# Attention with 256-query blocks, three score slots, and the product with V turned round

## What was changed

Blocks have 256 queries. A score tile now holds two key tiles x 256 queries x two heads, 1024 columns as before, in one of three slots; there are six `PT` buffers. In the product with V the exponentials are stationary and V with its ones moves, so queries lie on partitions and each query's sum is in column 64 beside its output. One PSUM bank (6) collects a block; VectorE inverts the sums and multiplies out of PSUM. TensorE transposes the normalized output of two heads for 1024 queries at a time (`atr`), and the result is stored as before. Fill has one bank (7) during attention, and four matmuls per group (`PER`), a group being two tiles, until its list is empty; the order in a group is scores, values, fill. The weights of the second feed-forward matmul are loaded every second group where it was every third step.

```diff
-QB = 512
+QB = 256
+NPT = 6
+PER = 4
...
+            if open_key is not None:
+                here += [("mm", open_key, dc + c) for c in range(PER)]
...
+            if at == 1:
+                free = [x for x in free if x[0] == 7]
...
-        pS = es.enter_context(nc.psum_tensor("pS", [128, 2, 1024], F32))
-        pO = es.enter_context(nc.psum_tensor("pO", [128, 2, 512], F32))
-        pF = es.enter_context(nc.psum_tensor("pF", [128, 2, 512], F32))
+        ps = es.enter_context(nc.psum_tensor("ps", [128, 8, 512], F32))
...
+            def attention_transposes(key):
+                h = key[1]
+                f = fill_bank(key)
+                pt = ps[:, f, :].bitcast(BF16)
+                e.wait_ge(s_norm, 4 * h + 4)
+                for i in range(8):
+                    ins = pe.transpose(pt[:, i * 128:(i + 1) * 128], att[:, h % 2, i, :], identb[:])
+                ins.then_inc(s_fill, 1)
...
+            def scores(t):
+                g, m = divmod(t, 2 * PAIR)
+                qb, j = divmod(m, 8)
+                r, sl = g % 3, 2 * (t % 3)
                 q = slice(qb * QB, (qb + 1) * QB)
...
+                if t >= 3:
+                    e.wait_ge(s_exp, t - 2)
                 for i in range(2):
                     kt = 2 * j + i
...
+                    k = slice(kt * 128, (kt + 1) * 128)
+                    for a in range(2):
+                        h = slice(64 * a, 64 * a + 64)
+                        ins = pe.matmul(ps[:, sl + a, i * QB:(i + 1) * QB], kp[h, r, k], qp[h, r, q],
+                                        start=True, stop=True, skip_group_check=True)
+                ins.then_inc(s_qk, 1)
...
+            def values(t):
...
+                if j == 0 and t > 0:
+                    e.wait_ge(s_norm, t // 8)
                 for i in range(2):
                     kt = 2 * j + i
...
-                    for a in range(2):
-                        ins = pe.matmul(pO[0:65, a, :], vt[nb][:, kt, (h + a) * 65:(h + a + 1) * 65],
-                                        PT[:, t % 4, a * 512:(a + 1) * 512], start=(kt == 0), stop=(kt == NKT - 1),
-                                        skip_group_check=True)
-                    ins.then_inc(s_pv, 1)
+                    for qt in range(2):
+                        for a in range(2):
+                            c = 65 * (2 * qt + a)
+                            ins = pe.matmul(ps[:, 6, c:c + 65], PT[:, t % NPT, a, i, qt * 128:(qt + 1) * 128],
+                                            vt[nb][:, kt, (h + a) * 65:(h + a + 1) * 65],
+                                            start=(kt == 0 and qt == 0 and a == 0),
+                                            stop=(kt == NKT - 1), skip_group_check=True)
+                ins.then_inc(s_pv, 1)
...
+            for n in range(NGRP):
+                scores(2 * n)
+                scores(2 * n + 1)
+                if n > 0:
+                    values(2 * n - 2)
+                    values(2 * n - 1)
                 for u in P.fill[n]:
                     unit(u)
...
             def block_out(m):
...
-                ve.tensor_copy(ue[0:65, m % 2, 0, :], pO[0:65, 0, :])
-                ve.tensor_copy(ue[0:65, m % 2, 1, :], pO[0:65, 1, :]).then_inc(s_ue, 1)
+                h, i = divmod(m, 4)
+                sums = ps[:, 6, 0:260].rearrange("q (c j) -> q c j", j=65)
+                e.wait_ge(s_pv, 8 * (m + 1))
+                ve.reciprocal(rc[:, m % 2, :], sums[:, :, 64]).then_inc(s_rc, 1)
...
+                ve.tensor_tensor(att[:, h % 2, 2 * i:2 * i + 2, :].rearrange("q t (a d) -> q (t a) d", d=64),
+                                 sums[:, :, 0:64], rc[:, m % 2, :].unsqueeze(2).broadcast_to([128, 4, 64]),
+                                 ALU.mult).then_inc(s_norm, 1)
```

More of the change, by code:

```diff
@@ L35 @@
 PAIR = 32
-NSTEP = NG * PAIR
+NGRP = NG * PAIR
+NTILE = 2 * NGRP
 NBLK = NG * NQB
+NHALF = 2 * NG
+NPT = 6
+PER = 4
 NK = NB * NHP
@@ L72, in __init__ @@
     def __init__(self):
-        self.pre = [[] for _ in range(NSTEP + 16)]
-        self.fill = [[] for _ in range(NSTEP)]
+        self.fill = [[] for _ in range(NGRP)]
         self.head = []
@@ L77, in __init__ @@
         self.make_head()
-        self.make_steps()
+        self.make_groups()
         self.make_ffn()
@@ L105, in qk, with proj @@
     def qk(self, g):
+        first = max(PAIR * (g - 2) + 1, 0)
         out = []
         for kind in ("k", "q"):
[L108 to L111, removed]
+            out += [(first, ("mm8", (kind, g, tb))) for tb in range(4)]
+            out.append((first, ("gn", ("gn", g, 1 if kind == "k" else 0))))
         return out
     def v(self, s, nb, tts):
[L115 to L133, removed]
+        first = 8 * PAIR + 1 if (s, nb) == (1, 1) else 0
+        return [(first, ("mm8", ("v", s, nb, tt))) for tt in tts]
+    def proj(self, tts):
+        return [(0, ("mm8", ("pj", 0, tt, nb))) for tt in tts for nb in range(2)]
     def ln2(self, b):
@@ L143, in ln2 @@
         return out
[L145 to L180, removed]
+    def make_groups(self):
+        main = []
         for g in range(1, 5):
-            one += self.qk(g) + self.v(0, 1, range(4 * g - 4, 4 * g))
+            main += self.qk(g) + self.v(0, 1, range(4 * g - 4, 4 * g))
@@ L183, in make_steps @@
         for g in range(5, 8):
[L184 to L188, removed]
-        for g in range(9, 13):
-            two += self.qk(g) + self.v(1, 1, range(4 * g - 36, 4 * g - 32))
-        two += self.qk(13) + self.qk(14) + [("pl", 0, tt) for tt in range(2)] + self.qk(15)
-        two.append(("soon", 9, ("over",)))
@@ L193, in make_steps @@
-        self.spread(8 * PAIR, NG * PAIR - 4, two + self.proj(0))
-        self.spread(14 * PAIR + 8, NG * PAIR - 2, self.ln2(0) + self.ln2(1))
+            main += self.qk(g)
+        main += self.v(1, 0, range(16)) + self.qk(8)
+        for g in range(9, 13):
+            main += self.qk(g) + self.v(1, 1, range(4 * g - 36, 4 * g - 32))
+        main += self.qk(13) + self.proj(range(0, 2)) + self.qk(14) + self.proj(range(2, 4)) + self.qk(15)
+        main += self.proj(range(4, 16))
+        due = [(16 * h + 18, ("atr", ("at", h))) for h in range(NHALF - 1)]
@@ new lines, in make_groups @@
+        side = [[] for _ in range(NGRP + 64)]
+        for gi in range(4):
+            at = 16 + PAIR * gi
+            side[at].append(("xl1", gi))
+            for i in range(4):
+                side[at + 4 + 2 * i].append(("st1", 4 * gi + i))
+            side[at + 13].append(("rs1", gi))
+            for i in range(4):
+                side[at + 15 + 4 * i].append(("ap1", 4 * gi + i))
+                due.append((at + 16 + 4 * i, ("tr", ("t", 16 + 4 * gi + i))))
+        side[9 * PAIR] += [("pl", 0, 0), ("pl", 0, 1)]
@@ new lines, in make_groups @@
+        due.sort(key=lambda d: d[0])
+        normed = 0
+        open_key, dc = None, 0
+        for i in range(NGRP):
+            here = self.fill[i]
+            if open_key is None:
+                if due and due[0][0] <= i:
+                    here.append(due.pop(0)[1])
+                elif main and main[0][0] <= i:
+                    u = main.pop(0)[1]
+                    if u[0] == "mm8":
+                        open_key, dc = u[1], 0
+                    else:
+                        here.append(u)
+                        if u[1][2] == 0:
+                            due.append((i + 2, ("gd", ("gd", u[1][1]))))
+            if open_key is not None:
+                here += [("mm", open_key, dc + c) for c in range(PER)]
+                dc += PER
+                if dc == NDC:
+                    key, open_key = open_key, None
+                    if key[:3] == ("q", 15, 3):
+                        side[i + 6].append(("over",))
+                    if key[0] == "pj" and key[3] == 1:
+                        if key[2] + 2 < NTT:
+                            here.append(("pl", 0, key[2] + 2))
+                        if key[2] in (3, 7):
+                            b = key[2] // 4
+                            at = normed = max(i + 3, normed)
+                            side[at].append(("rs2", b))
+                            for j in range(4 * b, 4 * b + 4):
+                                side[at].append(("xl2", j))
+                                side[at + 4].append(("ap2", j))
+                                due.append((at + 5, ("tr", ("t", 32 + j))))
+                                at += 5
+                            normed = at
+            due.sort(key=lambda d: d[0])
+            here += side[i]
@@ L196, in make_ffn @@
+        assert not main and not due and open_key is None and not any(side[NGRP:]), (main, due, side[NGRP:])
     def make_ffn(self):
+        self.ffn[1].append(("atr", ("at", NHALF - 1)))
         for b in range(1, NB - 1):
@@ L220, in number @@
             load(("x0", tt), tt)
[L221 to L228, removed]
-        for at, step in enumerate(steps):
+        steps = [self.head, *self.fill, *self.ffn]
```

(148 more changed lines are left out.)

97 lines of the change are left out of this document (23 added, 74 removed).

## What the kernel has to compute

```python
x = x + attn(layernorm(x))
x = x + ffn(layernorm(x))

def attn(x):
    qkv = x @ w_qkv + b_qkv                      # q, k, v: [b, 16 heads, 2048, 64]
    attn = softmax(einsum('bhqd,bhkd->bhqk', q, k) * 64 ** -0.5)
    out = einsum('bhqk,bhkd->bhqd', attn, v)
    return out.reshape(b, 2048, 1024) @ w_proj + b_proj

def ffn(x):
    h = fix8(x @ w1 + b1)                        # fix8: round to multiples of 1/256
    return fix8(fix8(pwl_gelu(h)) @ w2 + b2)
```

## The kernel as it stood

| | |
|---|---|
| time, median of 3 runs | 2509.54 us (2504.42 to 2652.88) |
| profiled execution | 2509.24 us, span of its slowest core 2506.4 us |
| TensorE busy | 2253.5 us (90%), 10896 matmuls |
| ScalarE busy | 1576.4 us (63%) |
| VectorE busy | 1349.2 us (54%) |
| idle before the exponentials | 253.4 us, 246.8 of it for scores on TensorE |
| granted TensorE clock, 700 to 800 us and 1000 to 1100 us | 1.00 |
| granted TensorE clock, 100 to 200 us and 1250 to 1350 us | 0.91 and 0.84 |

### Profiler output for the unedited kernel

The page is one execution under the profiler, slowest core; times in us unless marked ns, Lnnn a source line. Parts: engine busy times, 40 slices in busy tenths (PEclk is TensorE's granted clock), DMA queues, the critical chain, the costliest instruction groups (busy, mean ns, idle before and its releaser), DMA issues.

```text
span 2506.4 us, 34969 instructions; the slowest of 8 cores (2480.8 to 2506.4 us)
## 1 busy us (share of the span) xinstructions
PE 2253.5 (90%) x10896; PEld 927.9 (37%) x10896; DVE 1349.2 (54%) x2184; ACT 1576.4 (63%) x1607; POOL 86.0 (3%) x114
## 2 busy tenths in 40 slices
PE   3698999998999999999769977899999999999998
PEld 2233333333333333333223333344444444444443
DVE  3234444432232333333435569877778777877772
ACT  3387878888788888888748833354544454545440
POOL 0100000001000000000200000000000000000000
PEclk9899999999999999999979998999999999999999
DMA  7351442446112232111584445433433333344322
GB/s 168 42 100 34 82 83 56 84 62 113 32 37 42 41 44 37 29 33 46 113 184 150 146 166 194 149 120 125 152 121 126 120 120 118 121 131 140 110 76 76
DMA packets 221570, 245.86 MB, mean 98 GB/s; under 512 B 145168, under 2 KB 149264, under 8 KB 221392
## 3 DMA queue, kind: packets, MB, share of 16 engines
q1 hardware_dynamic: 143376, 206.88, 26.5%
q0 software_dynamic: 78016, 36.76, 11.8%
HBM read 228.42 MB, written 55.05 MB: 113 GB/s over the span
## 4 chain that ended last, share of the span: by engine, by line
PE 37%; DVE 26%; issue 15%; ACT 12%; DMA 8%; DVEq 1%; ACTq 1%; SPq 0%; POOL 0%; POOLq 0%
PE pO L556 11%; PE pS L538 8%; ACT PT L971 7%; PE pF L464 6%; DVE nf L860 5%; DVE g L858 5%; DVE g L855 5%; ACT g L988 4%; PE pF L471 4%; PE pO L615 4%; DVE nf L881 2%; PE pS L584 2%; DMA rb<-denb 2%; DMA dn<-dena 1%; DMA denb<-dn 1%
## 5 line engine op out<-in xcount | busy, mean ns | idle before, releaser
L971 ACT ACTIVATE PT<-pS,gb 128x1024 bf16<-128x1024 f32 x1024 | 1085.2, 1113 | 253.4 <-PE pS L540 246.8
L584 PE MATMUL pS<-xn,w1s 128*128 128x512 bf16 x2048 | 782.3, 383 | 21.7 <-ACT n L979 10.6
L615 PE MATMUL pO<-w2b,gbuf 128*128 128x512 bf16 x2048 | 735.9, 381 | 8.3 <-DVE gbuf L873 6.1
L556 PE MATMUL pO<-PT,vt 128*65 128x512 bf16 x2048 | 533.5, 383 | 20.4 <-DVE ue L835 19.9
L987 ACT ACTIVATE g<-nf 128x1024 f32<-128x1024 int16 x128 | 135.4, 1058 | 423.4 <-DVE nf L881 423.4
L538 PE MATMUL pS<-qp,kp 64*128 64x512 bf16 x1024 | 355.8, 384 | 48.0 <-ACT PT L971 42.4
L540 PE MATMUL pS<-qp,kp 64*128 64x512 bf16 x1024 | 360.5, 388 | 0.0
L556 PEld LDWEIGHTS pO<-PT,vt 128*65 128x65 bf16 x2048 | 223.5, 112 | 250.7 <-issue 55.3
L584 PEld LDWEIGHTS pS<-xn,w1s 128*128 128x128 bf16 x2048 | 201.8, 99 | 277.2 <-issue 53.1
L615 PEld LDWEIGHTS pO<-w2b,gbuf 128*128 128x128 bf16 x2048 | 200.9, 98 | 245.2 <-issue 14.4
L464 PE MATMUL pF<-xn,wqk 128*128 128x512 bf16 x1024 | 276.9, 383 | 14.1 <-DMA wqk<-wqkv 10.4
(11 more groups left out here) (92 smaller groups left out, 1345.9 us busy)
## 6 DMA issues: line engine op xcount, KB each, us to landing
w1s<-w1d SPq DMA_DIRECT2D x256, 256.0 KB, 4.2
xin<-x1s SPq DMA_DIRECT2D x56, 512.0 KB, 5.8
xin<-x SPq DMA_DIRECT2D x40, 512.0 KB, 5.9
rb<-denb SPq DMA_DIRECT2D x64, 256.0 KB, 3.6
out<-xin SPq DMA_DIRECT2D x32, 512.0 KB, 3.0
x1s<-xin SPq DMA_DIRECT2D x28, 512.0 KB, 3.0
xext<-x SPq DMA_DIRECT2D x16, 512.0 KB, 7.3
wqk<-wqkv POOLq DMA_DIRECT2D x32, 256.0 KB, 6.4
```

Of the source, the lines that this page charges most:

```text
L556: ins = pe.matmul(pO[0:65, a, :], vt[nb][:, kt, (h + a) * 65:(h + a + 1) * 65], PT[:, t % 4, a * 512:(a + 1) * 512], start=(kt == 0), stop ...
L584: ins = pe.matmul(pS[:, k % 2, h * 512:(h + 1) * 512], w1s[:, t % 5, dc, :], xn2[:, b % 2, dc, :], start=(dc == 0), stop=(dc == NDC - 1))
L615: ins = pe.matmul(pO[:, f, :], gbuf[b % 2][:, hm, tt * 128:(tt + 1) * 128], w2b[:, hm, nb * 512:(nb + 1) * 512], start=(hm == 0), stop=(hm ...
L971: sc.activation(PT[:, t % 4, :], pS[:, t % 2, :], AF.Exp, bias=gb[:, g:g + 1], scale=SCALE).then_inc(s_exp, 1)
```

## Forecast, written ahead of the run

TensorE, coupled to ScalarE through two slots, was taken to bound attention: 512 groups at 2.22 us, 1137 us, plus some 30 us stalls, against 1337 us before; feed-forward unchanged. 2510 - 170 = 2340 us, range 2275 to 2475 us.

## Measured

The kernel now needs 9.9% less time.

The changed kernel took 2261.6 us in the profiled execution, span 2260.1 us, where the kernel before had a span of 2506.4 us. The ratio of the two is 0.9008, 95% interval 0.8983 to 0.9033. Three of the four executions behind the median of 2362.26 us had a lower clock on one die, so that median is not used; the ratio rests on the executions without that, 2257.77 to 2261.6 us.

A forecast was written before the change was run, and what follows sets the result against it.

The forecast's parts named there:

- the price of the group: Attention stage: 2.22 us per group taken for 512 groups, 1137 us, from TensorE's 1.95 to 2.27 against ScalarE's 2.12.
- The coupling of the two engines: Attention stage: TensorE, coupled to ScalarE through two score slots, sets the pace, with a step of 2.49 us.
- The product's pitch: Product with V on TensorE: 16 matmuls of 65 columns at up to 0.056 us each, 0.90 us, or 0.6 if loads hide better.
- The exponentials: ScalarE in the attention stage: 1.06 us for each exponential, so 2.12 us for a step of two.
- upper bound for TensorE: TensorE's group at most 2.27 us, with the product at 0.90, scores about 0.5 and four fill matmuls 0.87.
- The 30 us allowed for stalls: Attention stage: some 30 us of block boundaries and DMA stalls remain, added to the 1137 us of groups.
- The slot: Scores on TensorE: a third slot takes away the wait for an exponential that frees one of only two slots.
- What was called off the path: VectorE and queues: removing copies, the DMA round trip and two multiplications of the sums relieves work off the path.
- The way to the other side: Product's stationary loads not hidden, 0.08 us or more per matmul: group 2.65 us, time 2540 us; slower by over 2%: 0.11.

## Looking back

### Why the prediction had the direction right and the size wrong

The prediction took TensorE and ScalarE for the engines that set the pace of the attention stage, expected the change to shorten TensorE's step until the two were nearly even, and forecast 2340 us, a gain of 170 us. The time was 2261.6 us, a gain of 246 us by spans, below the range that began at 2275 us.

**Main cause.** The gain comes from two parts that strengthen each other, and a smaller third. Turning the product with V round shortens it on TensorE from 0.90 to 0.52 us per group of two exponentials, and so TensorE's whole pass from 2.40 to 2.02 us. ScalarE needs 2.02 us for two exponentials, so a third score slot is then needed to keep both busy. Starting from the changed kernel, with the product alone turned back it took 2382.84 us; with the third slot alone taken away 2359.45 us; with both undone 2449.25 us. By spans the turned product is worth 90 us with two slots and 121 with three, the third slot 66 us without and 98 with the turned product, both 188 of the 246 us. The 59 us that remain are in the rest of the change.

**The step that failed** is the price of the group, 2.22 us. It rested on too high a price for the exponentials and on too high a price for the product; both are taken up below. The group came out at about 2.03 us. The coupling of the two engines, on which the forecast of a gain rested, was right.

**The product's pitch: the first mis-sized term.** The prediction took 0.056 us as the upper bound for a matmul with a new stationary tile, from transposes that move 128 columns, and 0.60 to 0.90 us for sixteen. They took 0.52 us, 0.032 us each: the bound from 128 columns did not carry over to 65. With 33 columns moving, sixteen still took 0.51 us, so fewer columns than 65 gain nothing that way. The Trainium skill, on the page TensorE: Matmul & The Clock Gate, section Back-to-back issue gap, gives about 81 ns for a stream of loads and matmuls at 128 columns; the traces here differ, with 0.056 us at 128 columns and 0.032 us at 65, and the measurement decides.

**The exponentials: the second mis-sized term.** The prediction divided busy time by count, 1083.1 / 1022 = 1.06 us, and set 2.12 us as ScalarE's floor. That figure held the latency of every exponential that began after a pause: before, they came in runs of two and four, the first of each with nothing ahead of it to overlap. In the kernel after, 170 in one run took 1.009 us each, so the floor is 2.02 us. Over 1022 exponentials ScalarE's busy time fell by 46.7 us. This floor alone kept the forecast too long: even with the product at its lowest, 0.60 us, a floor of 2.12 us gives 512 x 2.12 = 1085 us, with the 30 us of stalls a stage of 1115 us and a time of 2288 us.

**The group and the stalls.** The prediction's 2.22 us for the group lay between that floor and its upper bound for TensorE, 2.27 us. It came out at about 2.03 us (1036.4 us of exponentials over 511 pairs), which over 512 groups is 97 us less. TensorE's own 2.02 us did lie in the forecast 1.95 to 2.27 us, in part by luck: the product was 0.08 us under its lowest price, but fill took 0.96 us for 0.87 and scores 0.54 for 0.5. (The lower terms add up to 1.97, not 1.95.) The 30 us allowed for stalls were 67 us of idle time on ScalarE; this error went the other way and hid part of the error in the group. The stage was 1105 us where 1167 was forecast. Another 13 us lie before and behind the stage, where nothing had been expected; their cause was not looked for.

**The slot.** The prediction counted the third slot as the removal of a wait of 0.16 us in one step. The wait for exponentials on TensorE was 42.4 us in the kernel before, with TensorE the slower engine. With the product turned round and two slots it was 111.4 us. The likely reason is that every wait for a slot also holds up the product and the fill that stand behind it in TensorE's queue, and that between even engines this is not made up. A second cost was passed over: with two slots the eight score matmuls of a group often run as four and four, not in one row, and were busy 59 us longer with the turned product and 49 us without. So the slot was worth 66 us beside the old product and 98 beside the new.

**What was called off the path.** The prediction said that the copies and the round trip of the sums cost nothing. In the kernel before TensorE waited 19.9 us for VectorE to copy a block out; after, 4.9 us for the multiplication. And one edit was passed over: VectorE adds the two guard norms right after the second of them, where before it did so when the guard came up in its queue:

```diff
+                    if u[0] == "gn" and u[1][2] == 0:
+                        norms(u[1][1])
```

TensorE waited 20.7 us for that sum before and 1.2 us after, where it waits 9.0 us for the guard's squares instead. With product and slot both undone, the waits for block ends, guard and loads were 47 us less than before, and the stage 42 us shorter. That this edit and the block's end are what ended them was read from the waits, and not tried one by one; the place of the guard's matmuls among the fill changed as well.

**The way to the other side** was that loads of stationary tiles would not be hidden and each matmul would take 0.08 us. It did not happen: 0.032 us.

**Which engine sets the pace now.** Both take 2.02 us per group where fill runs, and the run with half of V's columns left TensorE's pass as it was. The trace of the kernel after says more. In the middle of the stage it is ScalarE: from 685 to 857 us its exponentials run without a gap, and TensorE waits 3.0 us for them. Over the whole stage ScalarE is idle 66.7 us. Four waits of 5 to 13 us make up 38 us of that, at the first groups and where TensorE waits for loads (10.4 us for weights, 23.3 us for attention output). By this count, an estimate, a shorter pass of TensorE could win back at most about the other 29 us; no run tried it.

### What to carry to other kernels

Price a matmul from one of the same number of moving columns, and an instruction that comes in a long row from the pitch of the longest unbroken run in the trace, not from busy time over count of runs with pauses. When a change makes two engines even, look at the buffers between them: here the third score slot was worth 98 us between even engines, although TensorE had waited only 42 us for slots while it was the slower one. A slot too few cost more here than the waits that the profile shows, since it also broke up rows of matmuls that overlap. And look for short waits of the engine that sets the pace on small results (a sum, a copy at a block's end), also where the engine that makes them is mostly idle: in the kernel before these were some 40 us.

### What was not expected of the hardware

A matmul of 65 columns with a new stationary tile of 128 columns each time follows the last at 0.032 us, though the load is shown 0.098 us long, and 33 columns make it no faster. Matmuls of 128 columns with a new tile each follow at 0.056 us. And the same exponential costs 1.009 us in an unbroken run, where runs of two take 2.12 us.
